# At most two scatters in flight, and ten of sixteen groups scaled by ScalarE

### What does this kernel compute?

```python
xn = layernorm(x)                          # x: 32 x 256 x 128 f32, 8192 tokens
def mixer(xn):                             # selective scan along the 256 tokens of a sequence
    x_proj, z = split(xn @ W_in.T)         # 2 x 256 channels
    x_conv = silu(causal_conv4(x_proj) + conv_b)
    alpha = sigmoid(0.1 * softplus(dt_in(x_conv) @ W_dt.T + b_dt))
    h = scan(clip(alpha, 0.01, 0.99), (1 - alpha) * B_gate * x_conv)
    return ((h * C_gate + D * x_conv) * silu(z)) @ W_out.T
def experts(xn):                           # 8 experts, hidden 256, the 2 best for each token
    top, sel = top_k(xn @ w_gate, 2); p = softmax(top)
    return sum_k p_k * ((silu(xn @ w1[sel_k]) * (xn @ w3[sel_k])) @ w2[sel_k])
out = x + mixer(xn) + experts(xn)
```

### What does the change do?

A scatter is issued only when the one two places before it has landed; the semaphores of the dispatch and of the ring are split in two for this. ScalarE scales the rows of groups 4 to 13, VectorE those of 0 to 3, 14 and 15. The inverse root is formed by ScalarE as exp(-0.5 ln(var)) with a Newton step on VectorE, where a square root and a reciprocal stood, and the mean enters as a shift. VectorE's front order is rewritten, and the second ranks come after group 11 in TensorE's order, where they came after group 7.

```diff
+ROWS_V = (0, 1, 2, 3, 14, 15)
+ROWS_A = tuple(g for g in range(GROUPS) if g not in ROWS_V)
+RANKS_AT = (3, 11, 15)
+ROOTS_AT = {6: 2, 8: 3}
...
+FLIGHT = 2
...
+        nrt = flat(gbuf[:, :, :])[:, 448:448 + QT]
+        rstd = sb("rstd", [P, QUARTERS, QT])
+        shift = sb("shift", [P, QUARTERS, QT])
...
-            sp.wait_ge(s_scat, 16 * TOP_K * TILES)
+            for b in range(FLIGHT):
+                sp.wait_ge(s_scat[b], 16 * TOP_K * TILES // FLIGHT)
             load_up(0, 0, True)
...
                 gp.wait_ge(s_slot, n + 1)
+                gp.wait_ge(s_xn, rows_v(q0 + qn))
+                if rows_a(q0 + qn):
+                    gp.wait_ge(s_xna, rows_a(q0 + qn))
                 for j in range(q0 * QT, (q0 + qn) * QT):
                     for k in range(TOP_K):
+                        sent = j * TOP_K + k
+                        if sent >= FLIGHT:
+                            gp.wait_ge(s_scat[sent % FLIGHT], 16 * (sent // FLIGHT))
                         gp.indirect_dma_start(xs_dram, bass.IndirectOffsetOnAxis(ap=slot_u[:, k, j:j + 1], axis=0),
-                                              xn_row[:, j, :], None).then_inc(s_scat, 16)
+                                              xn_row[:, j, :], None).then_inc(s_scat[sent % FLIGHT], 16)
 
 
             for t in range(MOE_TILES):
                 gp.wait_ge(s_dst, t + 1)
                 gp.wait_ge(s_yc, t + 1)
                 for j in range(GT):
+                    f = j % FLIGHT
+                    if j >= FLIGHT:
+                        gp.wait_ge(s_ys[t % OUTS][f], t // OUTS * (16 * GT // FLIGHT) + 16 * (j // FLIGHT))
+                    elif t:
+                        gp.wait_ge(s_ys[(t - 1) % OUTS][f], ((t - 1) // OUTS + 1) * (16 * GT // FLIGHT))
                     gp.indirect_dma_start(yt_dram, bass.IndirectOffsetOnAxis(ap=dst_u[:, t, j:j + 1], axis=0),
...
 
             for b in range(OUTS):
-                gp.wait_ge(s_ys[b], 16 * GT * len(range(b, MOE_TILES, OUTS)))
+                for f in range(FLIGHT):
+                    gp.wait_ge(s_ys[b][f], 16 * GT // FLIGHT * len(range(b, MOE_TILES, OUTS)))
...
             for g in range(GROUPS):
-                pe.wait_ge(s_xn, g + 1)
+                if g in ROWS_V:
+                    pe.wait_ge(s_xn, ROWS_V.index(g) + 1)
+                else:
+                    pe.wait_ge(s_xna, ROWS_A.index(g) + 1)
...
-                    if g == (q0 + qn) * QT // GT - 1:
+                    if g == RANKS_AT[n]:
                         if n == len(CHUNKS) - 1:
...
         def _(act):
-            act.preload_act_table_set("sqrt_and_others")
+            act.preload_act_table_set("natural_log_exp_and_others")
...
-                act.preload_act_table_set("natural_log_exp_and_others")
+                if n == 2:
+                    act.preload_act_table_set("natural_log_exp_and_others")
                 act.wait_ge(s_dlt, n + 1)
                 act.activation(den[:, J], dlt[:, J], ACT.Exp).then_inc(s_edl, 1)
 
-            for q in range(QUARTERS):
+            def normalise(g):
+                q = g * GT // QT
+                act.wait_ge(s_shift, q + 1)
+                for t in range(g * GT, (g + 1) * GT):
+                    at = slice(t - q * QT, t - q * QT + 1)
+                    last = act.activation(xn_row[:, t, 0:D], xacc[:, t, :], ACT.Identity,
+                                          bias=shift[:, q, at], scale=rstd[:, q, at])
+                last.then_inc(s_xna, 1)
+
+            def root(q):
                 act.wait_ge(s_var, q + 1)
-                act.activation(std, var, ACT.Sqrt).then_inc(s_std, 1)
-                if 0 < q < QUARTERS - 1:
-                    softmax_exp(q - 1)
-                    act.preload_act_table_set("sqrt_and_others")
-                for g in range(q * GROUPS // QUARTERS, (q + 1) * GROUPS // QUARTERS):
-                    act.wait_ge(s_xt, g + 1)
-                    act.activation(xnT[:, g * GROUP:(g + 1) * GROUP], PA[:, (g % 2) * 512:(g % 2) * 512 + 512],
-                                   ACT.Copy).then_inc(s_xnT, 1)
-                    if g - 1 in SETUP_AT:
-                        setup(SETUP_AT.index(g - 1))
+                act.activation(lnv[:, q], var[:, q], ACT.Ln).then_inc(s_lnv, 1)
+                act.wait_ge(s_lnv, q + 1)
+                act.activation(rst[:, q], lnv[:, q], ACT.Exp, scale=-0.5).then_inc(s_std, 1)
+
+            def take(g):
+                act.wait_ge(s_xt, g + 1)
+                act.activation(xnT[:, g * GROUP:(g + 1) * GROUP], PA[:, (g % 2) * 512:(g % 2) * 512 + 512],
+                               ACT.Copy).then_inc(s_xnT, 1)
+                if g - 1 in SETUP_AT:
+                    setup(SETUP_AT.index(g - 1))
+
+            root(0)
+            for g in range(QT // GT):
+                take(g)
+            root(1)
+            normalise(4)
+            normalise(5)
+            softmax_exp(0)
+            for g in range(4, GROUPS):
+                take(g)
+                if g in ROOTS_AT:
+                    root(ROOTS_AT[g])
+                if g + 2 < GROUPS and g + 2 not in ROWS_V:
+                    normalise(g + 2)
+                if g == 10:
+                    softmax_exp(1)
             def mix(g, slot, a, b, c, d):
...
 
-            def statistics(q):
-                ve.wait_ge(s_x[q] if q else s_x0, 16)
-                for j in range(QT):
+            def spread(q, j0, j1):
+                if j0 == 0:
+                    ve.wait_ge(s_x[q] if q else s_x0, 16)
+                for j in range(j0, j1):
                     if q == 0 and j == QT // 2:
                         ve.wait_ge(s_x[q], 16)
                     last = ve.bn_stats(st[:, j, :], xacc[:, q * QT + j, :])
                 link(last)
+
+            def variance(q):
                 for j in range(QT):
-                    last = ve.bn_aggr(mv[:, j, :], st[:, j, :])
+                    last = ve.bn_aggr(mv[:, q, j, :], st[:, j, :])
                 link(last)
-                ve.tensor_scalar(var, mv[:, :, 1], EPS, None, ALU.add).then_inc(s_var, 1)
+                ve.tensor_scalar(var[:, q], mv[:, q, :, 1], EPS, None, ALU.add).then_inc(s_var, 1)
                 ve.wait_ge(s_var, q + 1)
+
+            def factors(q):
                 ve.wait_ge(s_std, q + 1)
-                link(ve.reciprocal(rst, std))
-
-                link(ve.tensor_tensor(nrt, rst, rst, ALU.mult))
-                link(ve.tensor_tensor(nrt, nrt, var, ALU.mult))
-                link(ve.tensor_scalar(nrt, nrt, -0.5, 1.5, ALU.mult, ALU.add))
-                link(ve.tensor_tensor(rst, rst, nrt, ALU.mult))
-
-            def scale(q, first=0, last_g=QT // GT):
-                for j in range(first * GT, last_g * GT):
-                    t = q * QT + j
-                    last = ve.tensor_scalar(xn_row[:, t, 0:D], xacc[:, t, :], mv[:, j, 0:1], rst[:, j:j + 1],
-                                            ALU.subtract, ALU.mult)
-                    if j % GT == GT - 1:
-                        last.then_inc(s_xn, 1)
-                ve.wait_ge(s_xn, q * QT // GT + last_g)
-
-            def norm(q):
-                statistics(q)
-                scale(q)
+                link(ve.tensor_tensor(nrt, var[:, q], rst[:, q], ALU.mult))
+                link(ve.scalar_tensor_tensor(nrt, nrt, -0.5, rst[:, q], ALU.mult, ALU.mult))
+                link(ve.scalar_tensor_tensor(rstd[:, q], nrt, 1.5, rst[:, q], ALU.add, ALU.mult))
+                ve.scalar_tensor_tensor(shift[:, q], mv[:, q, :, 0], -1.0, rstd[:, q],
+                                        ALU.mult, ALU.mult).then_inc(s_shift, 1)
+
+            def scale(g):
+                q = g * GT // QT
+                ve.wait_ge(s_shift, q + 1)
+                for t in range(g * GT, (g + 1) * GT):
+                    at = slice(t - q * QT, t - q * QT + 1)
+                    last = ve.tensor_scalar(xn_row[:, t, 0:D], xacc[:, t, :], rstd[:, q, at], shift[:, q, at],
+                                            ALU.mult, ALU.add)
+                last.then_inc(s_xn, 1)
 
...
-            norm(0)
+            QG = QT // GT
+            spread(0, 0, QT)
+            variance(0)
+            factors(0)
+            for g in range(QG):
...
 
-            statistics(1)
+            spread(1, 0, QT)
+            variance(1)
             take_logits(0)
+            factors(1)
             choose(0)
-            scale(1, 0, 1)
+            spread(2, 0, QT // 2)
             place(0)
-            scale(1, 1)
-            statistics(2)
+            spread(2, QT // 2, QT)
+            variance(2)
+            spread(3, 0, QT // 2)
+            factors(2)
+            spread(3, QT // 2, QT)
+            variance(3)
             take_logits(1)
             choose(1)
-            scale(2)
+            factors(3)
+            for g in ROWS_V[QG:]:
+                scale(g)
             place(1)
-            norm(3)
             take_logits(2)
...
```

(28 more changed lines are left out.)

### What does the profiler show before the change?

How to read it: one execution, slowest core, us unless ns; L and a number is a source line. 1 busy time by engine, 2 the same in 40 slices (tenths; PEclk the granted TensorE clock), 3 DMA queues, 4 the chain that set the end, 5 groups by cost and what they waited for, 6 DMA issues and landing times.

```text
span 545.1 us, 8274 instructions
## 1 busy us (share of the span) xinstructions
PE 459.0 (84%) x2118; PEld 323.7 (59%) x2118; DVE 447.1 (82%) x945; ACT 313.7 (58%) x380; POOL 329.5 (60%) x317
## 2 busy tenths in 40 slices
PE   1668788788888889987999999999999989888752
PEld 0666653344433444444888888888888874444422
DVE  6899859789999999986976767777677757999894
ACT  1233237778888988886444444444444428888660
POOL 1047777788888868300577777777777777722200
PEclk9995668888999999998999999999999999999796
DMA  9501111951111101222455666566566630099992
GB/s 250 130 27 56 57 50 55 158 92 41 46 40 45 40 30 45 67 56 66 137 175 168 191 157 185 169 184 176 170 193 183 178 93 7 2 180 194 234 250 67
DMA packets 72567, 63.26 MB, mean 116 GB/s; under 512 B 9386, under 2 KB 64846, under 8 KB 72544
## 3 DMA queue, kind: packets, MB, share of 16 engines
q1 hardware_dynamic: 61152, 37.50, 27.2%
q0 software_dynamic: 11392, 25.53, 17.9%
HBM read 39.50 MB, written 25.31 MB: 119 GB/s over the span
## 4 chain that ended last, share of the span: by engine, by line
PE 45%; DVE 39%; issue 11%; ACT 3%; DMA 1%; DVEq 0%; SPq 0%; ACTq 0%
PE PD L575 13%; DVE acc L920 8%; DVE hbuf L884 4%; PE PA L565 3%; PE PA L561 3%; PE PB L561 3%; PE PA L562 3%; PE PB L562 3%; DVE ybuf L890 3%; PE PB L565 3%; DVE ybuf L896 3%; PE PD L548 3%; PE PC L447 3%; DVE gbuf L870 3%; PE PB L479 2%
## 5 line engine op out<-in xcount | busy, mean ns | idle before, releaser
L392 POOL DMA_INDIRECT moe_out<-xnT,dst_u x156 | 162.9, 1044 | 86.1 <-DVE xnT L1093 43.7
L384 POOL DMA_INDIRECT moe_in<-xn,slot_u x128 | 150.1, 1173 | 71.4 <-issue 41.5
L1052 DVE TENSOR_TENSOR xn<-xn,PB 128x1024 f32<-128x1024 f32 x39 | 47.6, 1220 | 39.8 <-PE PB L565 39.8
L575 PE MATMUL PD<-xn 128*128 128x128 f32 x624 | 76.1, 275 | 0.9 <-DVE xnT L1093 0.9
L920 DVE SCALAR_TENSOR_TENSOR acc<-PA,cw,acc 128x510 f32<-128x510 f32 (+2 forms) x96 | 68.8, 736 | 8.7 <-ACT acc L661 8.6
L575 PEld LDWEIGHTS PD<-xn 128*128 128x128 f32 x624 | 72.8, 192 | 1.1 <-issue 1.0
L726 ACT ACTIVATE xn<-PA 128x1024 f32<-128x1024 f32 x39 | 40.0, 1026 | 38.5 <-PE PA L565 38.3
L468 PE MATMUL PA<-xnT,WinT 128*128 (+1 forms) x64 | 37.9, 722 | 27.6 <-DVE acc L920 26.6
L490 PE MATMUL PC<-xc,Wc 128*128 128x512 f32 x128 | 60.2, 614 | 0.0
L509 PE MATMUL PD<-xc,WgB 128*128 128x512 f32 x128 | 57.5, 592 | 0.0
L479 PE MATMUL PB<-WoT,y 128*128 128x128 f32 x256 | 37.2, 305 | 21.3 <-DVE y L901 21.3
(11 more groups left out here) (145 smaller groups left out, 923.7 us busy)
## 6 DMA issues: line engine op xcount, KB each, us to landing
xn<-in_L_ffn_w_dram SPq DMA_DIRECT2D x117, 128.0 KB, 2.5
xn<-moe_in SPq DMA_DIRECT2D x39, 266.0 KB, 3.5
xacc<-moe_out POOLq DMA_DIRECT2D x16, 512.0 KB, 7.8
out_dram<-xacc SPq DMA_DIRECT2D x8, 512.0 KB, 6.4
moe_out<-xnT,dst_u POOLq DMA_INDIRECT x156
moe_in<-zrow SPq DMA_DIRECT2D x8, 266.0 KB, 7.8
moe_in<-xn,slot_u POOLq DMA_INDIRECT x128, 2.4
xacc<-in_L_attn_x_dram SPq DMA_DIRECT2D x2, 512.0 KB, 4.5
```

What stands on the lines that cost most here:

```text
L384: gp.indirect_dma_start(xs_dram, bass.IndirectOffsetOnAxis(ap=slot_u[:, k, j:j + 1], axis=0), xn_row[:, j, :], None).then_inc(s_scat, 16)
L392: gp.indirect_dma_start(yt_dram, bass.IndirectOffsetOnAxis(ap=dst_u[:, t, j:j + 1], axis=0), yo[t % OUTS][:, j, :], None, bounds_check=PAI ...
L575: last = pe.matmul(PD[:, 512 + j * D:512 + (j + 1) * D], hid[b][:, k * SLOTS + j * P:k * SLOTS + (j + 1) * P], w2b[b][:, k * D:(k + 1) * D ...
L1052: ve.tensor_tensor(hid[b], sil, PB[:, :], ALU.mult).then_inc(s_hid, 1)
```

### How fast was the old version?

| | us |
|---|---|
| median of 3 runs | 546.22 |
| profiled execution | 546.94 |
| its span in the trace | 545.1 |
| VectorE busy | 447.1 (82%) |
| TensorE busy | 459.0 (84%) |
| GpSimd busy | 329.5 (60%) |
| ScalarE busy | 313.7 (58%) |
| DMA, issue to landing, median: expert weights 128 KB | 2.5 |
| expert rows 266 KB | 3.5 |
| zero fill 266 KB | 7.8 |
| gather 512 KB | 7.8 |

### Faster or slower?

Change in run time: +11.7%.

The changed kernel takes 612.15 us (median of 10 runs, 605.78 to 619.37) where the kernel before takes 546.63 us beside it (median of 10): the ratio is 1.117, 95% interval 1.112 to 1.122. It is 65.5 us slower. The ratio is that of the means of the fast runs alone: two of the ten (616.23 and 619.37 us) ran in a slower state. The profiled execution took 612.3 us, with a span of 610.5 us in the trace.

What follows compares the result with a forecast made beforehand. VectorE in the front, then GpSimd's scatters, were taken as the bound. The dispatch uses up the front's gain; the combine's 22 us less about 8 us of slack gives 14 us slower: 560 us, between 533 and 590.

Steps and rivals of the forecast that it cites:

- What bounds it: Whole kernel: VectorE bounds the front, then GpSimd's scatters one after another; with two in flight, each costs half a round trip.
- The front: Before the mixer: ten of sixteen groups' scaling leaves VectorE, 10.9 us and some idle time; mixer starts 10 to 14 us earlier.
- The dispatch: 128 scatters before the experts: 1.6 us each, 205 us, 13 us more plus some 5; experts start about where they did.
- The slack at the end: After the gathers: the last lands near 528 of a span of 545, so about 8 us are slack.
- 1.5 us for an expert scatter: Combine, 156 scatters during the experts' loads: 1.5 us each where 1.36 was measured, making it 22 us later.

### Why was the prediction wrong?

I forecast 560 us, between 533 and 590, most likely slower; it is 612.15, so the direction was right and the size was not.

The main cause of the outcome is the limit of two expert scatters in flight. The limit added alone to the kernel before gives 611.25 us; the change without the limit gives 540.97 us; with the limit in the dispatch alone it is 548.56 us. So the limit on the 156 expert scatters costs about 64 us (612.15 - 548.56; the ratios to the kernel before, 1.117 and 1.000, say the same), that on the dispatch 7.6 (548.56 - 540.97), and the new front gives about 7.7 us where nothing hides it (548.62 - 540.97, against the kernel before beside it).

**What bounds it: right.** The forecast said that GpSimd's chain of scatters would set the time, and that with two in flight a scatter costs half a round trip. With four in flight and every wait still in place the kernel took 541.47 us, as fast as without any wait: four issues of 1.28 us cover the longest landing, 4.2 us, and two (2.6 us) do not.

**The front: oversized, and without effect on the outcome.** I expected the mixer 10 to 14 us earlier, by taking ten groups' scaling off VectorE. It starts 3.2 us earlier. VectorE lost the work, but then waited 8.78 us for ranks that now come after group 11 and 4.95 us for logits. ScalarE scales a group in 1.64 us, while VectorE took 1.09 (4.36 for four groups), and this work stands between ScalarE's copies out of PSUM, for which TensorE's next matmuls then wait. Two timeline rows of the changed kernel, and TensorE's wait for such copies between 40 and 72 us (us in total, times, longest):

```profile
56.42 0.58 ACT L688 ACTIVATE xnT<-PA 128x512 f32<-128x512 f32 x1
56.90 1.64 ACT L676 ACTIVATE xn<-xacc,shift,rstd 128x128 f32<-128x128 f32 x4
...
PE PC L476 <- ACT xnT L688: 3.9, 2, 2.5
```

That this order in the front is what kept the gain small is read from these rows; no run moved it. The 7.7 us are also more than the 3.2 at the mixer's start: without the limit the first mixer phase itself was 2.3 us shorter (173.5 from 175.8), for which no run gives the reason.

**The dispatch: right.** I estimated 1.6 us a scatter, a front's gain used up, and the experts starting where they did. It took 1.65 us; the first expert weights were rounded at 250.26 where it was 248.84; with the limit there alone the kernel took 1.000 of the time before.

**The slack at the end: right.** I put it at 8 us; the stretch from the first gather to the end gave back 9.5.

**The step that failed: 1.5 us for an expert scatter, which measured 1.81.** The difference of 0.31 us, 156 times, is 48 us; 560 + 48 = 608 is the result within 1%. I took the round trip from the last expert scatter of the kernel before: 2.75 us from its start until GpSimd went on, 1.38 us for each of two, and added 0.12 for the traffic of the loads, so 3.0 us for two. Measured were 3.62 (2 x 1.81). That one scatter was a poor sample of the round trip, as the trace of the kernel before shows: GpSimd's first instruction behind the wait for its landing came at 474.6, and the gather that followed started at 475.25.

```profile
L396 POOLq EVENT_SEMAPHORE  x2: 43/43/43, 474.6 to 474.7; - x2
```

So the 2.75 us were 2.1 of landing and 0.7 of restart, the time from the landing to the start of what had waited for it. With two in flight both are longer.

- The landing: 2.1 us is the least that any expert scatter of the changed kernel took; their median is 2.7, the mean too. That is 0.6 us more in a round trip, where I had allowed 0.24. The loads of the weights weigh about as I thought: with an eighth of their bytes the scatters came every 1.72 us in place of 1.83, which is 0.22 in a round trip, and the median landing went from 2.7 to 2.3 (all between 300 and 400 us). The other 0.4 or so I had put at nothing; whether the loads of the expert rows or the other scatter in flight cause it, no run separates.
- The restart: 3.62 less a landing of 2.7 leaves 0.9 us, 0.2 more than in my sample. An expert scatter starts 0.76 to 0.85 us after a landing for which GpSimd stands idle, and 1.0 on the mean where the landing comes while GpSimd is still issuing the other scatter (0.98 us).

Together that is 0.8 us more for two, less the 0.24 allowed: about 0.6, or 0.3 for each scatter. These means are worked out scatter by scatter from the semaphore records of the trace of the changed kernel.

A large part of the restart is the bounds check of the expert scatters, for which a MOVE goes ahead on GpSimd's queue. While nothing blocks the queue this costs nothing that shows; in the kernel before the last MOVE stands at 453.6, its scatter at 472.5:

```profile
L392 POOLq MOVE  x156: 29/29/29, 262.5 to 453.6; - x156
```

Behind a wait the MOVE comes after the landing. A dispatch scatter, which has no check, starts about 0.3 us after its landing; given the same check, the dispatch went from 1.65 to 1.80 us a scatter, and the kernel from 612.15 to 629.58 us. So the check is very likely one reason why an expert scatter costs more than a dispatch scatter. It is not what the forecast missed, though, since the gather in my sample restarted nearly as late.

The Trainium skill, "DMA: Bandwidth & Descriptors", section "Anatomy of one DMA — SWDGE (gpsimd) path", says that a DMA issued from GpSimd has a fixed cost of about 2 us, most of it the wait for the write to be confirmed, and that semaphore waits happen on the issuing sequencer and not in the DMA engines. The traces here agree: a dispatch scatter of 128 rows lands after 2.3 us at the least, with two, with four and without a limit, an expert scatter after 2.1 with two, and the wait shows as idle time on GpSimd.

The forecast left out the ring of eight result buffers: a lag of more than eight tiles stops VectorE too (66.5 us of waits for the scatters of eight tiles ago), but the gathers stand behind the last scatter in any case, so this moved the experts and, as far as the traces show, not the end.

### What carries over to other kernels?

A limit on DMAs in flight costs nothing as long as depth times issue pitch is above the round trip (landing and restart); where it is not, with two in flight, each costs half a round trip. Compare the two by the landing times of the busiest phase, before choosing the depth, and not by one transfer at the phase's end. Here two cost 64 us in the expert phase and four cost nothing that shows. Count into the round trip all that the issuing engine must do after the wait, measured on the same form of instruction; what an unblocked queue hides, a blocked one pays.

### What did the runs show of the hardware?

- A bounds check on an indirect DMA costs nothing that shows on an unblocked queue (1.28 us a scatter against 1.27 without one). Behind a wait it added 0.3 us to a round trip of two on the mean of the dispatch (1.80 against 1.65 us a scatter), and 0.5 in the rows shown (3.17 against 2.69).
- Fewer scatters in flight did not make one land much sooner: the median expert landing was 3.0 us without a limit, 2.9 with four and 2.7 with two; the last one, with none behind it, took 2.1.
- ScalarE took 0.41 us to scale a 128x128 f32 tile (1.64 for four), VectorE 0.27 (2.16 for eight).
